# Mamba mixer: the causal mask moved into unused rows of the running-sum matmul, and the turned sums spread by small on-chip transfers

**Profile.** One profiled execution on the slowest core, in us unless ns is written; L12 is line 12 of the kernel. 1 busy time (PEld: TensorE's weight loads), 2 busy tenths in 40 slices (PEclk: granted clock), 3 DMA queues, 4 the chain that ended last, 5 costly groups with the idle time before them and its releaser, 6 DMA issues. The chain is left out here.

```text
span 1403.2 us, 27454 instructions
## 1 busy us (share of the span) xinstructions
PE 1229.4 (88%) x8580; PEld 1072.8 (76%) x8580; DVE 1033.4 (74%) x3121; ACT 863.0 (62%) x1885; POOL 919.8 (66%) x1087
## 2 busy tenths in 40 slices
PE   2899999999999999999999999749989898998960
PEld 2678778777877877877777787549989898888950
DVE  3788998998999999899899989644434434443894
ACT  2677777777777677777777777524434434444553
POOL 0567777667766766766776676626667666673586
PEclk9899999999999999999999999859999999999985
DMA  4700011001101100100110100135676676664565
GB/s 155 246 1 31 28 31 50 26 27 44 34 26 37 41 26 30 49 26 26 45 34 26 33 32 20 38 110 152 166 176 169 159 181 156 163 163 101 183 204 171
DMA packets 113926, 119.90 MB, mean 85 GB/s; under 512 B 20880, under 2 KB 100048, under 8 KB 113872
## 3 DMA queue, kind: packets, MB, share of 16 engines
q1 hardware_dynamic: 99536, 96.16, 21.7%
q0 software_dynamic: 14336, 23.08, 8.7%
HBM read 70.63 MB, written 48.56 MB: 85 GB/s over the span
## 5 line engine op out<-in xcount | busy, mean ns | idle before, releaser
L1055 POOL TENSOR_TENSOR mamba_arena<-mamba_arena 128x512 f32<-128x512 f32 (+2 forms) x384 | 383.2, 1009 | 239.1 <-DVE mamba_arena L832 193.8
L476 PE MATMUL bank<-identity,mamba_arena 128*128 128x128 f32 x704 | 112.4, 279 | 53.3 <-DVE mamba_arena L941 27.7
L832 DVE TENSOR_TENSOR mamba_arena<-bank,mamba_arena 128x512 f32<-128x512 f32 (+1 forms) x224 | 136.4, 610 | 18.7 <-PE bank L520 10.0
L476 PEld LDWEIGHTS bank<-identity,mamba_arena 128*128 128x128 f32 x704 | 84.8, 146 | 80.1 <-issue 27.3
L1407 PE MATMUL bank<-xt_hi,wsgu_hi 128*128 128x256 f32 x384 | 113.9, 297 | 6.1 <-DVE xt_lo L1781 2.7
L1407 PE MATMUL bank<-xt_lo,wsgu_hi 128*128 128x256 f32 x384 | 109.3, 285 | 0.0
L1407 PE MATMUL bank<-xt_hi,wsgu_lo 128*128 128x256 f32 x384 | 109.2, 284 | 0.0
L685 ACT ACTIVATE mamba_arena<-bank 128x512 f32<-128x512 f32 x192 | 100.4, 540 | 9.0 <-PE bank L476 6.4
L832 DVE TENSOR_TENSOR mamba_arena<-bank_s,mamba_arena 128x1024 f32<-128x1024 f32 x64 | 77.9, 1217 | 3.5 <-ACT bank_s L725 2.2
L1407 PEld LDWEIGHTS bank<-xt_hi,wsgu_hi 128*128 128x128 f32 x384 | 73.7, 192 | 7.6 <-DVE xt_lo L1781 3.3
L689 ACT ACTIVATE mamba_arena<-x_all,mamba_arena 128x256 f32 (+1 forms) x128 | 69.5, 594 | 13.0 <-DVE mamba_arena L878 7.8
(11 more groups left out here) (376 smaller groups left out, 4494.2 us busy)
## 6 DMA issues: line engine op xcount, KB each, us to landing
experts_arena<-in_egu SPq DMA_DIRECT2D x64, 256.0 KB, 3.5
routed_sum<-zeros SPq DMA_DIRECT2D x1, 8320.0 KB, 29.1
x_all<-in_x SPq DMA_DIRECT2D x32, 256.0 KB, 2.7
token_table<-mamba_arena SPq DMA_DIRECT2D x64, 128.0 KB, 1.7
normed_transposed<-mamba_arena SPq DMA_DIRECT2D x32, 256.0 KB, 2.1
experts_arena<-normed_transposed SPq DMA_DIRECT2D x32, 256.0 KB, 3.6
experts_arena<-in_edown SPq DMA_DIRECT2D x64, 128.0 KB, 2.9
experts_arena<-routed_sum SPq DMA_DIRECT2D x32, 256.0 KB, 3.5
```

Of the source, the lines that this page charges most:

```text
L476: return nc.tensor.transpose(out, in_, identity[:, :])
L832: return nc.vector.tensor_tensor(out, a, b, op)
L1055: return nc.gpsimd.tensor_tensor(out, a, b, op)
```

**Old kernel.**

| what | value |
| --- | --- |
| time, median of three runs | 1409.17 us (1408.44 to 1410.65) |
| span of the profiled execution | 1403.2 us |
| one step of the mixer, from one load of x to the next | 27.0 us (479.68 to 506.70 us) |
| busy in 480 to 507 us | PE 25.70, DVE 24.66, ACT 20.09, POOL 18.91 us |
| granted TensorE clock there | 1.00 |
| GpSimd's product that writes `run_moving` (L1055) | 60.6 us busy in all, 1893 ns each, 32 times |
| matmuls on `run_moving` | 128 in all, medians 578 ns (L660) and 530 ns (L524) |

**Task.**

```python
dt = jax.nn.softplus(dt + dt_bias)
A = -jnp.exp(A_log)
dA = jnp.exp(dt * A)

def step(h, inp):
    dA_t, dtx_t, B_t, C_t = inp
    h = h * dA_t[:, :, None, None] + dtx_t[..., None] * B_t[:, None, None, :]
    y = jnp.einsum('bhpn,bn->bhp', h, C_t)
    return (h, y)
...
y = y + D[None, None, :, None] * x
y = y * jax.nn.silu(z)
```

**Modification.**

- `run_moving` now has a block of its own for each batch. The running sums use four rows per head and batch (two parts of high and low) in an order in which a head's rows are adjacent.
- GpSimd's product is gone. SyncE issues eight transfers for each batch, one per head, each copying four partitions of 512 bytes from `run_t` into that head's block of `run_moving`; the other rows stay as set up.
- The rows of `run_fixed` and `run_moving` that a batch doesn't use hold, from the set-up on, a pattern that brings the mask for pairs of tokens, so the bf16 matmul is gone. A pair that lies within the same two tokens is not covered by it; GpSimd multiplies `cb` by the 0/1 matrix `upto` at the end of the step.
- The bound on dt\*A is 88 in place of 128, and the set-up builds the patterns.

```diff
-        run_moving = part("run_moving", NH, P)
+        run_moving = part("run_moving", NB, NH, P)
...
# set-up, VectorE
-                nc.vector.tensor_copy(identity_bf[:, :], identity[:, :])
-                nc.vector.tensor_scalar(later_bf[:, :], beyond[:, :], -BURIED, None, ALU.mult)
...
+                nc.vector.tensor_scalar(pair_own, pair_of, row_pair, None, ALU.is_equal).then_inc(s_pairs, 1)
+                nc.vector.tensor_scalar(pair_past, pair_of, row_pair, -BURIED, ALU.is_lt, ALU.mult).then_inc(s_pairs, 1)
...
+                for first, b, back in MASK_ROWS:
+                    rows = slice(first, first + 32)
+                    nc.vector.tensor_copy(run_fixed[rows, b, :], pair_own[rows])
+                    if first < HALF:
+                        nc.vector.memset(plain(run_moving[rows, 1 - b]), 0.0)
+                    nc.vector.tensor_copy(run_moving[rows, b], pair_past[rows].unsqueeze(1).broadcast_to([32, NH, P]))
...
# SyncE, between the store of the normed rows and that of the weights
+                    if real(j0):
+                        eng.wait_ge(run_kept, j0 + 1)
+                        for b, seg_done in enumerate((seg_done0, seg_done1)):
+                            if real(j0 - 1):
+                                eng.wait_ge(seg_done, j0)
+                            for h in range(NH):
+                                rows = slice(32 * b + 4 * h, 32 * b + 4 * h + 4)
+                                eng.dma_start(plain(run_moving[rows, b, h, :]), plain(run_t[rows, :])).then_inc((run_spread0, run_spread1)[b], 16)
...
# TensorE, batch 1 (j1); batch 0 (j0) alike, with run_spread0 and block 0
+                        eng.wait_ge(run_spread1, 128 * j1 + 128)
                         for q in range(2):
-                            nc.tensor.matmul(bank_s[:, q, :], run_fixed[:, 1, :], run_moving[:, 4 * q:4 * q + 4, :].rearrange("p h t -> p (h t)"),
-                                             start=True, stop=False)
-                            last = nc.tensor.matmul(bank_s[:, q, :], identity_bf[:, :], later_bf[:, :].unsqueeze(1).broadcast_to([P, 4, P]),
-                                                    start=False, stop=True)
+                            last = nc.tensor.matmul(bank_s[:, q, :], run_fixed[:, 1, :], run_moving[:, 1, 4 * q:4 * q + 4, :].rearrange("p h t -> p (h t)"),
+                                                    start=True, stop=True)
                         last.then_inc(seg_done1, 1)
...
# VectorE, ahead of the product decay[:, 0] = bank_s * cb
+                        eng.wait_ge(cb_masked, j1 + 1)
...
# GpSimd
-                    if real(j0):
-                        if real(j0 - 1):
-                            eng.wait_ge(seg_done1, j0)
-                        eng.wait_ge(run_kept, j0 + 1)
-                        tt(run_moving[0:HALF, :, :], run_t[0:HALF, :].unsqueeze(1).broadcast_to([HALF, NH, P]),
-                           head_of[0:HALF, :].unsqueeze(2).broadcast_to([HALF, NH, P]), ALU.mult).then_inc(run_spread, 1)
...
+                    if real(j0):
+                        eng.wait_ge(cb_ready, j0 + 1)
+                        tt(cb, cb, upto[:, :].unsqueeze(1).broadcast_to([P, NB, P]), ALU.mult).then_inc(cb_masked, 1)
```

More of the change, by code:

```diff
@@ L45 @@
 HALF = P // 2
-BOUND, GRID, BURIED = 128.0, 12288.0, 32768.0
+BOUND, GRID, BURIED = 88.0, 12288.0, 32768.0
 def is_number(j):
@@ L115, in build @@
         upto_bf = sb("upto_bf", [P, P], BF16)
-        identity_bf = sb("identity_bf", [P, P], BF16)
-        later_bf = sb("later_bf", [P, P], BF16)
         count_now = sb("count_now", [P, 1])
@@ L126, in build @@
         memory = ExitStack()
-        arena = [memory.enter_context(nc.sbuf_tensor("mamba_arena", [P, 21250], F32)), 0]
+        arena = [memory.enter_context(nc.sbuf_tensor("mamba_arena", [P, 17700], F32)), 0]
         def view(*shape):
@@ L192, in build @@
         xnt_hi, xnt_lo = part("xnt_hi", KD, NB, HALO + P), part("xnt_lo", KD, NB, HALO + P)
-        run_moving = part("run_moving", NH, P)
+        run_moving = part("run_moving", NB, NH, P)
         run_fixed = part("run_fixed", NB, P)
         head_of = memory.enter_context(nc.sbuf_tensor("head_of", [P, NH], F32))
-        run_t = memory.enter_context(nc.sbuf_tensor("run_t", [P, P], F32))
-        run_parts = memory.enter_context(nc.sbuf_tensor("run_parts", [P, 2, NB, 2, 2 * NH], F32))
+        run_t = part("run_t", P)
+        run_parts = memory.enter_context(nc.sbuf_tensor("run_parts", [P, 2, NB * NH, 2, 2], F32))
         a_all = memory.enter_context(nc.sbuf_tensor("a_all", [P, 6 * NH], F32))
-        steps_a = a_all[:, 0:4 * NH].rearrange("p (b k h) -> p b k h", b=NB, k=2)
+        steps_a = a_all[:, 0:4 * NH].rearrange("p (b h k) -> p b k h", b=NB, k=2)
         sp["a"] = a_all[:, 4 * NH:6 * NH].rearrange("p (b h) -> p b h", b=NB)
@@ L207, in build @@
         wsdown_raw = x_all[:, 0, STEPS // 2 + KD * 2 * FS // DM:STEPS // 2 + KD * 2 * FS // DM + FS // P, :]
+        pair_of = arena[0][:, setup_start + KD * E_IN:setup_start + KD * E_IN + P]
+        pair_own, pair_past = (arena[0][:, setup_start + KD * E_IN + n * P:setup_start + KD * E_IN + (n + 1) * P] for n in (1, 2))
+        row_pair = arena[0][:, setup_start + KD * E_IN + 3 * P:setup_start + KD * E_IN + 3 * P + 1]
+        row_heads = arena[0][:, setup_start + KD * E_IN + 3 * P + 1:setup_start + KD * E_IN + 3 * P + 33].rearrange("p (m h) -> p m h", h=NH)
+        MASK_ROWS = ((0, 1, 0), (32, 0, 32), (64, 1, 32), (96, 0, 64))
         w_in_raw = arena[0][:, setup_start:setup_start + KD * E_IN].rearrange("p (k e) -> p k e", k=KD)
@@ L220, in build @@
         s_head = sem("s_head")
+        s_iota, s_rows, s_pairs, s_heads = sem("s_iota"), sem("s_rows"), sem("s_pairs"), sem("s_heads")
         with nc.Block() as block:
@@ L236, in _ @@
                                         fill=0.0, base=0, pattern=[[-1, P]], channel_multiplier=1).then_inc(s_sel, 1)
+                nc.gpsimd.iota(pair_of, pattern=[[1, HALF], [0, 2]], base=0, channel_multiplier=0,
+                               allow_small_or_imprecise_dtypes=True).then_inc(s_iota, 1)
+                nc.gpsimd.iota(row_pair, pattern=[[1, 1]], base=0, channel_multiplier=1,
+                               allow_small_or_imprecise_dtypes=True).then_inc(s_iota, 1)
             @block.vector
@@ L246, in _ @@
                 nc.vector.tensor_copy(upto_bf[:, :], upto[:, :])
-                nc.vector.tensor_copy(identity_bf[:, :], identity[:, :])
-                nc.vector.tensor_scalar(later_bf[:, :], beyond[:, :], -BURIED, None, ALU.mult)
-                nc.vector.tensor_reduce(head_of[:, :], identity[:, :].rearrange("p (m h) -> p h m", h=NH), AX.X,
-                                        ALU.add).then_inc(s_head, 1)
+                nc.vector.tensor_reduce(row_heads, identity[:, :].rearrange("p (m h j) -> p m h j", h=NH, j=4), AX.X, ALU.add).then_inc(s_heads, 1)
@@ L251, in _ @@
+                dve.wait_ge(s_heads, 1)
+                nc.vector.tensor_reduce(head_of[:, :], row_heads.rearrange("p m h -> p h m"), AX.X, ALU.add).then_inc(s_head, 1)
                 nc.vector.memset(plain(run_fixed[:, :, :]), 0.0).then_inc(s_head, 1)
-                dve.wait_ge(s_head, 2)
+                dve.wait_ge(s_iota, 2)
+                for first, b, back in MASK_ROWS:
+                    rows = slice(first, first + 32)
+                    nc.vector.tensor_scalar(row_pair[rows], row_pair[rows], -float(back), None, ALU.add).then_inc(s_rows, 1)
@@ new lines, in _ @@
+                dve.wait_ge(s_rows, 4)
+                nc.vector.tensor_scalar(pair_own, pair_of, row_pair, None, ALU.is_equal).then_inc(s_pairs, 1)
+                nc.vector.tensor_scalar(pair_past, pair_of, row_pair, -BURIED, ALU.is_lt, ALU.mult).then_inc(s_pairs, 1)
+                dve.wait_ge(s_head, 2)
+                dve.wait_ge(s_pairs, 2)
+                for first, b, back in MASK_ROWS:
+                    rows = slice(first, first + 32)
+                    nc.vector.tensor_copy(run_fixed[rows, b, :], pair_own[rows])
+                    if first < HALF:
+                        nc.vector.memset(plain(run_moving[rows, 1 - b]), 0.0)
+                    nc.vector.tensor_copy(run_moving[rows, b], pair_past[rows].unsqueeze(1).broadcast_to([32, NH, P]))
@@ L253, in _ @@
                 for b in range(NB):
                     nc.vector.tensor_copy(run_fixed[32 * b:32 * b + 32, b, :], ones[32 * b:32 * b + 32, :])
-                nc.vector.tensor_scalar(run_moving[HALF:P, :, :], head_of[HALF:P, :].unsqueeze(2).broadcast_to([HALF, NH, P]),
-                                        -1.0, None, ALU.mult)
+                for b in range(NB):
+                    rows = slice(HALF + 32 * b, HALF + 32 * b + 32)
+                    nc.vector.tensor_scalar(run_moving[rows, b], head_of[rows, :].unsqueeze(2).broadcast_to([32, NH, P]), -1.0, None, ALU.mult)
@@ L328, in build @@
         run_turned = sem("run_turned")
```

(15 more changed lines are left out.)

**Effect.** The edit cost 3.6% of the run time.

The kernel with the change took 1456.5 us (median; 1453.7 to 1460.4) beside 1408.8 us for the kernel before: 1.036 of it, 95% interval 1.032 to 1.039, some 48 us slower. The profiled execution spans 1452.0 us (before: 1403.2).

The account below looks back on a forecast made before the run. The bound passes between engines within 27.0 us steps, TensorE binding from batch 0's running sums; 0.45 us of transfer lateness against 0.4 us saved gives +0.05 us a step, nearly 2 us in all: 1411 us, range 1397 to 1428.

Parts of the forecast that it names:

- What bounds the step, and what the pair of matmuls is worth: TensorE from batch 0's running sums to next transposes: removed pair saves 0.4 us a step, at most 13 us; batch 1's nothing.
- The time that the eight transfers take: SyncE, from run_t to batch 0's running-sum matmuls: 5.1 us against 4.66 available, so 0.45 us late a step.
- bad case: Batch 0's transfers with a landing of 2 us and a pitch of 0.5: 5.55 us, giving 1425 us; slower overall 0.44.
- The prediction's rule: Batch 0's sums, each step: 0.45 us late against 0.4 us saved, +0.05 us a step, nearly 2 us in all.
- the plain sum of 4.7 us: Batch 0's transfers: seven pitches and one landing, 3.3 + 1.4 us, would just do; then 1397 us; faster overall 0.38.
- The first step: Start of the mixer: no term of its own; a steady step's gain of at most 0.4 us was taken x 32.
- GpSimd "binds nowhere near": GpSimd in each step: loses 1.9 us, gets a mask product estimated at 0.6 us; both free.
- The set-up: Larger set-up ahead of the steps: priced by no row, put at some tenths of a us.

Follow-up runs that it names:

- the mask alone: The changed kernel with run_moving written by GpSimd again, one product for each batch, and no on-chip transfers: 1415.3 us, 1.007 of the kernel before.

**Why the prediction was wrong.**

The main cause of the measured 48 us: the running-sum matmuls of batch 0 wait for transfers that come late, 17 us once at the start and 1.05 us in each of 31 later steps. With the zero fill moved out of the transfers' way the kernel took 1439.2 us in place of 1456.5. With two more transfers ahead of batch 0's eight, the step at full clock went from 28.2 to 29.45 us, their two issues in full. With four in place of eight (four heads' rows not brought), TensorE no longer waited for them, and the step at full clock was 26.67 us: 1.5 us less than 28.2, which is what the eight transfers are late. With the sums spread by GpSimd again and everything else kept, the kernel took 1415.3 us in place of 1456.5.

- **What bounds the step, and what the pair of matmuls is worth: right.** The prediction said that TensorE's stretch from batch 0's running sums to the next step's first transposes is on the path, that batch 1's pair is taken up by the wait for VectorE, and that 0.4 us a step can be won at most. The stretch from these sums' weight load to the next group's shrank from 0.81 to 0.35 us. With GpSimd spreading the sums and no product of `cb`, a step lasted 26.65 us against 27.0 before, and the kernel took 1395.0 us, 0.993.
- **The time that the eight transfers take: mis-sized, and it makes the loss of each step.** The prediction put them at 5.1 us, from a pitch of 0.47 us and a landing of 1.4 us with a little added. They took 6.2 us: 7 x 0.63 = 4.4 us of issues, and 1.8 us from the start of the last issue to the matmul. Even its bad case, a pitch of 0.5 and a landing of 2 us, was below that; it is 5.5 us, not the 5.55 that was written, and would give 1423 us and not 1425. Against 4.66 us available the measured 6.2 is 1.55 us late. The prediction's rule, lateness less the 0.4 us saved, makes 1.15 us a step of it; 1.2 us was measured in the middle (28.2 against 27.0). The rule held and its input was wrong. The pitch was read from set-up loads of 128 partitions, whose issue took 0.43 us; an issue to four partitions took 0.577 us. The pitch is 1.1 us of the error against the plain sum of 4.7 us, the landing 0.4 us. The Trainium skill, "DMA: Bandwidth & Descriptors", section "Why a DMA increments its semaphore by 16 and not by 1", says that a transfer uses the largest number of engines up to 16 that divides both patterns' outer sizes, and that the issuing sequencer itself writes what is missing to 16. By that rule four partitions use four engines and leave 12 to SyncE; the longer issue agrees, but no run here varied the number of partitions alone, and in the kernel before an issue from 64 partitions, which by that rule uses all 16 engines, took 0.49 us where one from 128 took 0.33. Why the issue is longer stays open. The same page puts the fixed cost of one transfer at about 2.0 us, in section "Anatomy of one DMA — SWDGE (gpsimd) path", measured for GpSimd's queue; the 1.8 us here are near it.
- **The first step: left out.** The prediction multiplied a steady step by 32 and never asked what stands on SyncE's queue when the first sums come. The fill of 8.3 MB stood there: SyncE was held for 23.5 us in the issue behind it, the first transfer left 17 us after `run_t` (the turned sums) was written, and most of that stays: with the fill in pieces the kernel was still 14.6 us ahead of the changed one at the last of the 32 steps. The rows for this were in the profile of before, where the same issue lasted 23.6 us and harmed nobody.
- **GpSimd "binds nowhere near": right for the change as it is.** The prediction put the product of `cb` by the 0/1 matrix at 0.6 us and called it free; it took 0.64 us. Added alone to the kernel before it cost nothing (0.999). With four transfers and the product, the step at full clock was 26.67 us; without the product, GpSimd spreading the sums, it was 26.65. It costs something only beside more work on GpSimd: with the matmul pair gone and GpSimd writing `run_moving` in two products of 1.89 us, it lasted 1.12 us, stood ahead of the norm's chain, VectorE waited 1.1 us for that chain, and the step was 27.33 us; with it taken away there, 26.65 us.
- **The set-up: right.** VectorE ended its larger set-up at 12.3 us and then still waited 0.9 us for a load. Of the 19.1 us at the start, 1.7 are there because the first load of x was issued at 19.24 us in place of 17.54, behind weights that landed later; with the same set-up it was issued at 17.6 to 17.8 us in the five other kernels that have it, so the set-up itself costs 0.1 to 0.3 us.

**What to carry to other kernels.**

One product on an otherwise free engine was replaced by eight transfers in a row on a path: what counts is the pitch of the issues times their number plus one landing, against the distance from the producer to the consumer in the trace, and the pitch has to come from transfers of the same shape. Before a queue gets work that somebody waits for, look through all that already stands on it, at the start above all; a long fill costs nothing there only as long as nobody waits behind it. Where a trial lands within half a us of break-even in a step, ask first whether fewer transfers would do: four in place of eight took the wait away here.

**What the runs showed of the hardware.**

- An issue on SyncE's queue took 0.577 us to four partitions of 512 bytes (one each 0.63 us), where 128-partition loads at set-up took 0.43 us (one each 0.47 us).
- The issue that followed a transfer of 8.3 MB in one piece took 23.5 us; with the fill in five pieces of 1.7 MB, the issue of the load of x behind a piece took 0.7 to 1.3 us, where it took 0.44 us without a piece ahead of it.
- The granted clock fell to 0.50 (1.2 GHz) for some us in steps in which TensorE had waited, but not in all of them. With two transfers ahead, 2.5 us idle and then 0.50 or little more for over 2 us made one step 1.4 us longer; after the same wait in the next step the clock stayed at 1.00. With four transfers, twelve steps were about 1.3 us longer (28.00 against 26.67). In the changed kernel three of 17 steady steps had a mean of 0.94 and were no longer than the rest. What TensorE did before a fall is shown for one step each. In the kernel before, with waits of 1.1 us, the mean of the granted clock from 100 to 800 us was 1.00.
- GpSimd's product by `upto` and a VectorE product of 128x512 start nearly together, and the one that starts second takes longer. With the mask alone VectorE began first, took 0.66 us, and GpSimd 1.12. In the kernel as changed, this timeline, GpSimd began first, took its 0.64 us, and VectorE 1.08:

```profile
454.81 0.64 POOL L1085 TENSOR_TENSOR mamba_arena<-mamba_arena,upto 128x256 f32<-128x256 f32 x1
...
454.92 1.08 DVE L861 TENSOR_TENSOR mamba_arena<-mamba_arena 128x512 f32<-128x512 f32 x1
```

The Trainium skill, "SBUF — State Buffer", section "SBUF: two separate sides", says of the port pair that VectorE and GpSimd share that it goes to whichever starts first, GpSimd or a VectorE instruction with two inputs in SBUF, for the whole instruction, and that the other is blocked; both timelines agree, within 0.2 us.
